# A two-layer graph network: the first two units' products set between the h W groups with W loaded first, and the last two blocks and the first aggregations put in another order

**Profiler page.** One profiled execution on the slowest core, in us unless ns is written; L12 is line 12 of the kernel. 1 busy time (PEld: TensorE's weight loads), 2 busy tenths in 40 slices (PEclk: granted clock), 3 DMA queues, 4 the chain that ended last, 5 costly groups with the idle time before them and its releaser, 6 DMA issues.

```text
span 595.5 us, 8989 instructions
## 1 busy us (share of the span) xinstructions
PE 527.2 (89%) x2992; PEld 308.9 (52%) x2992; DVE 455.1 (76%) x586; ACT 453.7 (76%) x379; POOL 33.2 (6%) x64
## 2 busy tenths in 40 slices
PE   7998889989797989798989899798989899687996
PEld 7843335545454545363545455454545455365885
DVE  6577968897786888687889798788888894455883
ACT  3377959998979697887898789979889892436660
POOL 3100000000000000000000000000000001001111
PEclk8799999999999999898999899999999999897999
DMA  8028518999999999999999999999999999741111
GB/s 307 3 100 273 106 36 183 223 219 212 225 196 226 194 200 210 212 185 234 201 233 220 210 236 198 228 209 229 204 231 216 216 203 185 212 141 63 45 44 35
DMA packets 300263, 108.76 MB, mean 183 GB/s; under 512 B 284720, under 2 KB 295360, under 8 KB 297680
## 3 DMA queue, kind: packets, MB, share of 16 engines
q1 hardware_dynamic: 300208, 108.45, 85.1%
q10 hardware_dynamic: 32, 0.01, 0.0%
HBM read 30.81 MB, written 6.32 MB: 62 GB/s over the span
## 4 chain that ended last, share of the span: by engine, by line
SPq 36%; PE 20%; DMA 12%; ACT 11%; DVE 10%; issue 10%; POOLq 0%; POOL 0%; DVEq 0%; ACTq 0%
SPq L305 15%; SPq L313 13%; DMA probs_hi_t<-probs_hi 9%; PE ps_relu L859 9%; PE ps_q L796 4%; ACT logits L548 3%; DVE probs_lo L1019 3%; ACT probs_hi L556 3%; SPq L323 2%; PE ps_q L772 2%; SPq L275 1%; DMA hidden_in<-hidden_scratch 1%; ACT ps_relu L540 1%; SPq L297 1%; DMA x<-in_x 1%
## 5 line engine op out<-in xcount | busy, mean ns | idle before, releaser
L796 PE MATMUL ps_q<-h_w_split,probs_hi_t 128*128 128x512 f16 x1024 | 250.9, 390 | 43.5 <-DMA probs_hi_t<-probs_hi 41.9
L796 PEld LDWEIGHTS ps_q<-h_w_split,probs_hi_t 128*128 128x128 f16 x1024 | 94.9, 100 | 162.2 <-issue 37.2
L540 ACT ACTIVATE ps_relu<-dst_rows,src_bias 128x2048 f32<-128x2048 f32 x63 | 124.0, 1968 | 56.9 <-DVE small L1010 56.7
L1010 DVE CUSTOM_DVE_ANT_0 logits<-ps_relu,adj_rows 128x2048 f32<-128x2048 f32 x48 | 110.0, 2291 | 46.8 <-PE ps_relu L782 44.9
L805 PE MATMUL ps_q<-h_w_split,probs_lo_t 128*128 128x256 f16 x1024 | 122.3, 273 | 0.7 <-DMA probs_lo_t<-probs_lo 0.6
L1019 DVE SCALAR_TENSOR_TENSOR probs_lo<-logits,small,probs_hi 128x2048 f16<-128x2048 f32 x48 | 112.7, 2349 | 6.0 <-ACT probs_hi L556 6.0
L805 PEld LDWEIGHTS ps_q<-h_w_split,probs_lo_t 128*128 128x128 f16 x1024 | 99.9, 98 | 25.5 <-DMA probs_lo_t<-probs_lo 2.7
L556 ACT ACTIVATE probs_hi<-logits,small 128x2048 f16<-128x2048 f32 x48 | 95.4, 1988 | 0.1
L548 ACT ACTIVATE logits<-logits,small 128x2048 f32<-128x2048 f32 x48 | 95.4, 1988 | 0.0
L859 PE MATMUL ps_relu<-hidden_split,mask_columns 128*128 128x512 f32 x256 | 62.8, 406 | 6.3 <-DVE hidden_split L1108 5.6
L859 PEld LDWEIGHTS ps_relu<-hidden_split,mask_columns 128*128 128x128 f32 x256 | 49.6, 195 | 18.2 <-DVE hidden_split L1108 6.3
(11 more groups left out here) (89 smaller groups left out, 322.5 us busy)
## 6 DMA issues: line engine op xcount, KB each, us to landing
adj_rows<-in_adj SPq DMA_DIRECT2D x16, 1024.0 KB, 6.3
dst_rows<-dst_scratch SPq DMA_DIRECT2D x4, 1024.0 KB, 5.6
x_all<-in_x SPq DMA_DIRECT2D x4, 512.0 KB, 6.8
x<-in_x SPq DMA_DIRECT2D x16, 128.0 KB, 2.5
x_scratch<-x SPq DMA_DIRECT2D x16, 128.0 KB, 2.0
hidden_scratch<-hidden SPq DMA_DIRECT2D x16, 128.0 KB, 2.2
out<-out_rows SPq DMA_DIRECT2D x16, 128.0 KB, 1.7
x_in<-x_scratch SPq DMA_DIRECT2D x1, 1792.0 KB, 8.3
```

The source lines that it names most:

```text
L540: nc.scalar.activation(R[:, :], rows, ACT.Relu, scale=(1.0 - SLOPE) / SLOPE, bias=src[:, bass.ds(u, 1)]).then_inc(relu_ready, 1)
L796: last = nc.tensor.matmul(ACC[parity][:, :], TA[:, e, b, :], H[:, h, b, :], start=(h == 0 and b == 0), stop=False)
L1010: nc.vector.tensor_tensor_reduce(out=logits_of(h, parity), in0=R[:, :], in1=ADJ[:, parity, :], scale=-1.0, scalar=3.0e38, op0=ALU.add, op1 ...
```

**Old kernel.**

| what | value |
|---|---|
| time, median of 3 runs | 596.38 us (595.22 to 596.96) |
| the profiled execution, its own time | 597.32 us |
| its span in the profile | 595.5 us |
| TensorE busy | 527.2 us, 89% |
| VectorE busy | 455.1 us, 76% |
| ScalarE busy | 453.7 us, 76% |
| q1, share of 16 DMA engines' span | 85.1% |
| DVE, slices 34 to 37 of 40 | 4 4 5 5 tenths |
| chain of waits, by engine | SyncE's queue 36%, PE 20%, DMA 12%, ACT 11%, DVE 10% |

**Reference program.**

```python
h = relu(layernorm(x))
ht = (h @ W0).reshape(N, 4, 256).transpose(1, 0, 2)      # W0: 256 x 1024
src = einsum('hnd,hd->hn', ht, a[:, :256, 0])
dst = einsum('hnd,hd->hn', ht, a[:, 256:, 0])
e = leaky_relu(src[:, :, None] + dst[:, None, :], 0.01) + adj[None]
x = x + einsum('hij,hjd->hid', softmax(e), ht).mean(axis=0)
h = relu(layernorm(x))
A = (adj != 0)
x = x + A @ (h @ W1 + b1) / sum(A, axis=0)[:, None]
```

**Modification.** The load of W is issued ahead of the four loads of x, and the largest |W|, the transposes of W and the products with `a` come ahead of x's transposes; six idle matmuls (`keep_warm(6)`) go. Group 0 of h W is put ahead of the score matmuls, group 1 between them. The whole work of unit 0's slot (its product, with the seed, logits, exponential and halves of later units) is put behind group 21 on every engine, that of unit 1's slot behind group 26; these products write bank 0, so groups from 17 on use banks 1 to 3 in turn. At the other end, the first part of the hidden rows is loaded in block 14 and no longer in block 15, the last block's residual sum and normalization come ahead of other hidden rows' work and of the column sums (`degree`), and the aggregation begins with part 0 on all four accumulators.

```diff
+        def bank_of(g):
+
+            return PW[g % 4 if g < 17 else 1 + (g - 17) % 3]
...
-            load_x(0)
-            load_x(1)
             sp.dma_start(WR[:, :, :], w0.rearrange("(k p) d -> p k d", p=P)).then_inc(w0_in, 16)
-            load_x(2)
-            load_x(3)
+            for g in range(4):
+                load_x(g)
...
-                if final(ib) and h == 0:
+                if isinstance(ib, int) and ib == NB - 2 and h == 1:
                     sp.wait_ge(probs_lo_ready, UNITS - 4)
+                    load_hidden(0)
+                if final(ib) and h == 1:
+                    sp.wait_ge(probs_lo_ready, UNITS)
                     sp.wait_ge(mask_in, 16 * NB)
-                    load_hidden(0)
-                if final(ib) and h == 2:
-                    sp.wait_ge(probs_lo_ready, UNITS)
                     load_hidden(1)
...
             load_hidden(2)
-            store_hidden(NB - 2)
             sp.wait_ge(unit_multiplied, UNITS - 3)
             sp.wait_ge(x1_stored, 16 * (NB - 2))
             sp.dma_start(X1R[:, 0:CH - 1, :, :], paired(x1_dram)[:, 0:CH - 1, :, :]).then_inc(x1_in[0], 16)
+            store_hidden(NB - 2)
             store_x1(NB - 1)
...
             a_columns()
-            h_relu(1)
             w_columns(0)
             w_columns(1)
+            w_high(0)
             h_columns(0)
+            h_high(0)
+            h_relu(2)
             h_columns(1)
-            w_high(0)
-            h_high(0)
             h_columns(2)
+            h_high(1)
             h_columns(3)
-            h_high(1)
-            act.wait_ge(sd_summed, 1)
-            nc.scalar.activation(SD[:, :], DSP, ACT.Copy).then_inc(sd_ready, 1)
             h_high(2)
-            act.wait_ge(src_transposed, 1)
-            nc.scalar.activation(
-                src[:, :].rearrange("p (c q h) -> p c q h", c=4, h=HEADS),
-                SRT.rearrange("p (q c r) -> p c q r", q=4, c=4)[:, :, :, 3 * HEADS:4 * HEADS],
-                ACT.Copy, scale=(1.0 - SLOPE) / SLOPE).then_inc(src_ready, 1)
             h_high(3)
...
-                    hidden_high(1)
                 if final(ib) and h == 3:
                     cast(0, 1, 1)
+                    h1_relu(ib - 1)
...
+                hw_high(20)
+                relu_term(4, 0)
+                hw_high(21)
+                exp(3, 3, 0)
+                slot_high(0, 0, 0)
+                hw_high(22)
+                hw_high(23)
+                slot_next(0, 0, 0)
+                for g in range(24, 27):
+                    hw_high(g)
...
+                slot_high(0, 1, 0)
+                slot_next(0, 1, 0)
+                for g in range(27, GROUPS):
+                    hw_high(g)
...
-            h1_relu(NB - 2)
             cast(1, 0, 2)
+            cast(1, 1, 3)
+            hidden_high(1)
             hidden_high(2)
-            cast(1, 1, 3)
             h1_relu(NB - 1)
             hidden_high(3)
...
             keep_warm(12)
             pe.wait_ge(a0_in, 16)
             nc.tensor.transpose(PGB[:, 0:2 * HEADS * FK], AR[:, :], ident[0:2 * HEADS * FK, 0:2 * HEADS * FK]).then_inc(a_turned, 1)
-            turn_h(0)
             pe.wait_ge(w0_in, 16)
             for half in range(2):
                 for h in range(2 * half, 2 * half + 2):
@@ -711,11 +739,10 @@
                             f = h * F + d * P
                             last = nc.tensor.transpose(R[:, c:c + P], WR[:, k, f:f + P], ident[:, :])
                 last.then_inc(w_turned, 1)
-            pe.wait_ge(a_ready, 1)
-            turn_h(1)
             pe.wait_ge(wt_ready, 1)
             pe.wait_ge(w_max_ready, 1)
             nc.tensor.transpose(MAXT, WM[:, 0:1], ident[:, :]).then_inc(w_max_turned, 1)
+            pe.wait_ge(a_ready, 1)
             pe.wait_ge(wt_ready, 2)
             for h in range(HEADS):
                 for k in range(FK):
@@ -726,14 +753,9 @@
             pe.wait_ge(w_max_found, 1)
             nc.tensor.matmul(MAXB, ident[0:1, 0:1].to_broadcast([1, P]), WM[0:1, 2:4],
                              start=True, stop=True).then_inc(w_max_spread, 1)
-            keep_warm(6)
+            turn_h(0)
+            turn_h(1)
             turn_h(2)
-            pe.wait_ge(wa_ready, 1)
-            scores(0)
-            scores(1)
-            turn_h(3)
-            scores(2)
-            scores(3)
...
-                if g == 0:
-                    pe.wait_ge(ht_ready, 4)
+                if g <= 2:
+                    pe.wait_ge(ht_ready, 3 if g < 2 else 4)
                 if pair == 0 and b % 4 == 0:
                     pe.wait_ge(h_hi_ready, b // 4 + 1)
                     pe.wait_ge(h_lo_ready, b // 4 + 1)
                 if b == 0:
                     pe.wait_ge(w_lo_ready, pair + 1)
                 if g >= 4:
-                    pe.wait_ge(hw_lo_ready, g - 3)
+                    pe.wait_ge(hw_lo_ready, g - 3 if g < 20 else g - 2)
                 i = 0
                 for left, right in ((0, 0), (0, 1), (1, 0)):
                     for k in range(FK):
-                        last = nc.tensor.matmul(PW[g % 4][:, :], HS[:, left, k, b * P:(b + 1) * P], WS[:, right, k, c],
+                        last = nc.tensor.matmul(bank_of(g), HS[:, left, k, b * P:(b + 1) * P], WS[:, right, k, c],
                                                 start=(i == 0), stop=(i == 5))
                         i += 1
...
                 multiply(u, k, ib, h, parity)
                 if h == 1 and past(ib, 2):
                     hidden(ib - 2)
+                if final(ib) and h == 3:
+                    transpose_h1(ib - 1)
                 multiply_low(k, h, parity)
-                if h == 3 and past(ib, 1):
+                if h == 3 and past(ib, 1) and not final(ib):
                     transpose_h1(ib - 1)
-            for g in range(GROUPS):
-                weigh(g)
-                if g == 0:
-                    src_columns()
-                if g == 2:
-                    spread_dst0()
-                if g % 5 == 0 and 1 <= g // 5 <= 4:
-                    seed(g // 5 - 1, g // 5 - 1)
-            pe.wait_ge(hw_lo_ready, GROUPS)
-            pe.wait_ge(w1_in, 16)
+            def prefix():
+                weigh(0)
+                pe.wait_ge(wa_ready, 1)
+                scores(0)
+                scores(1)
+                turn_h(3)
+                weigh(1)
+                scores(2)
+                scores(3)
+                weigh(2)
+                src_columns()
+                weigh(3)
+                weigh(4)
+                spread_dst0()
+                for g in range(5, 22):
+                    weigh(g)
+                    if 6 <= g <= 18 and g % 4 == 2:
+                        seed((g - 6) // 4, (g - 6) // 4)
+                pe.wait_ge(hw_lo_ready, NB + 1)
+                slot(0, 0, 0)
+                for g in range(22, 27):
+                    weigh(g)
+                slot(0, 1, 0)
+                for g in range(27, GROUPS):
+                    weigh(g)
+                pe.wait_ge(hw_lo_ready, GROUPS)
+                pe.wait_ge(w1_in, 16)
             def body(ib, parity):
-                for h in range(HEADS):
+                if isinstance(ib, int) and ib == 0:
+                    prefix()
+                for h in range(2 if isinstance(ib, int) and ib == 0 else 0, HEADS):
                     slot(ib, h, parity)
...
             split = [2 * hi for lo, hi in PARTS]
+            pe.wait_ge(hid_lo_ready, 1)
+            aggregate(0, 0, 0, split[0])
+            hidden(NB - 2)
+            for j in range(1, BUFS):
+                aggregate(j, j, 0, split[0])
+            transpose_h1(NB - 1)
             pe.wait_ge(hid_lo_ready, 2)
-            aggregate(0, 0, 0, split[1])
-            hidden(NB - 2)
-            aggregate(1, 1, 0, split[1])
-            transpose_h1(NB - 1)
+            aggregate(0, 0, split[0], split[1])
+            hidden(NB - 1)
+            for j in range(1, BUFS):
+                aggregate(j, j, split[0], split[1])
             pe.wait_ge(hid_lo_ready, 3)
-            aggregate(0, 0, split[1], split[2])
-            aggregate(1, 1, split[1], split[2])
-            aggregate(2, 2, 0, split[2])
-            hidden(NB - 1)
-            aggregate(3, 3, 0, split[2])
+            for j in range(BUFS):
+                aggregate(j, j, split[1], split[2])
...
-            x_stats(0)
-            x_stats(1)
-            x_norm(0)
-            x_bias(1)
             vec.wait_ge(w0_in, 16)
             nc.vector.tensor_reduce(WM[:, 0:1], WR[:, :, :], AX0.XY, ALU.max, apply_absolute_value=True)\
                 .then_inc(w_max_ready, 1)
-            x_stats(2)
+            x_stats(0)
             vec.wait_ge(w_max_turned, 1)
             link(nc.vector.tensor_reduce(WM[0:1, 4:5], MAXT, AX0.X, ALU.max))
             link(nc.vector.tensor_scalar(WM[0:1, 2:3], WM[0:1, 4:5], 1e-30, None, ALU.max))
             nc.vector.reciprocal(WM[0:1, 3:4], WM[0:1, 2:3]).then_inc(w_max_found, 1)
```

(156 more changed lines are left out.)

**Predicted.** The prediction took TensorE's idle time to bound the start's gain and the opening matmuls to limit the tail. From 596.4 us it took 6.5 for the start and 8 for the tail: 582 us, range 574 to 590.

**Effect.** New time over old: 0.9916, so faster.

The changed kernel takes 591.80 us (median of 6 runs, 588.86 to 593.81) where the kernel before takes 596.38 us (6 runs, 595.22 to 598.28): ratio 0.9916, 95% interval 0.9889 to 0.9943, so 5.0 us less (3.4 to 6.6). The profiled execution took 588.86 us, the fastest of the six; its span is 587.1 us. The profile of the kernel before is of an execution of 597.32 us, so the two profiles lie further apart than the medians.

What follows compares the result with a forecast made beforehand.

Steps and rivals of the forecast that it cites:

- 6.5 us from the start: Prologue and h W groups: 5 us from filling TensorE's idle time plus an estimated 1.5 from earlier W and shorter front.
- 8 us from the end: Tail: the last block's residual sum comes earlier, the opening matmuls then limit, and 8 us are gained.
- I count 5: h W groups: two slots among them fill TensorE's idle time, 5.5 us and 1.4 before unit 0's product; 5 us gained.
- the earlier W and the shorter front give an estimated 1.5 more: Prologue: loading W earlier and a shorter front gain 1.5 us, as the scores still have to be computed.
- whatever the first units gain is carried to the tail whole: Between groups and tail: waits run mostly through SyncE's transposes, so the first units' gain should reach the tail whole.
- 9 us earlier: Tail: with column sums and other hidden rows behind it, the last block's residual sum comes some 9 us earlier.
- the aggregation's own matmuls, which the prediction said stay: Tail: the aggregation itself, 46.09 us following the opening matmuls, stays as it is.
- The rival named ahead: Groups stall by two slots of 5 us and the tail still waits for the same transfers: 599 us; slower given 0.04.

**Why the prediction was wrong.**

**What was said and what came.** 582 us was forecast, 574 to 590; it came to 591.8 us. The direction was right; 14.4 us were counted and 5.0 came (3.4 to 6.6). The sum had two terms, 6.5 us from the start and 8 us from the end. Measured apart, the change at the end alone took 590.2 us where the kernel before took 598.1 (ratio 0.9889, 0.9817 to 0.9961), and the change at the start alone 600.2 us (ratio 1.0040, 1.0015 to 1.0066). In the profiles the end's gain is steadier than in these times: from the last product to the end of the span there are 76.1 to 77.3 us in the five kernels with the old end, and 69.7 and 69.8 in the two with the change's end, 6.3 to 7.6 us less. So the main cause of the outcome is that the reordered end carries the whole gain, some 6.6 us, and the reordered start takes some 2.4 us of it away.

**The step that failed: "I count 5".** The prediction bounded the gain of setting the first two units' products between the groups by TensorE's idle time, 5.5 us in the groups and 1.4 ahead of unit 0's product, and took it that filling the stretch from 80 to 90 us, where the other engines ran dry, would win most of it. The stretch was filled: TensorE busy 10.00 of 10 us, the DMA engines 0.75 where they had 0.00. But the bound was not the gain. The products stand behind group 21, and 4.1 of those 6.9 us lay ahead of it. Group 21 on TensorE, before and then after:

```profile
67.31 4.06 PE L772 MATMUL ps_q<-w_split,h_split 128*128 128x512 f16 x18 [0.61 <-DVE h_w_split L994]
```

```profile
70.07 1.47 PE L794 MATMUL ps_q<-w_split,h_split 128*128 128x512 f16 x6 [1.19 <-DVE h_w_split L1038]
```

From there to the product of unit 2, with the same groups and products between in another order, the kernel before needed 28.84 us (96.15 - 67.31), 2.8 of them idle, and the changed kernel 29.35 (99.42 - 70.07), 3.4 of them idle; the three other profiled kernels with the products between the groups have 29.35 or 29.36. So the interleaving, counted at 5 us gained, lost 0.5, and the other 2.8 us by which unit 2 is late were lost before group 21, to the late scores of the next step and to the order of the seeds. Two things were seen of the interleaving.

- The seeds are paced by other engines. A seed waits for the relu term, which waits for the logits of the unit before and stands among evictions, exponentials and halves on ScalarE. The old order put five groups between two seeds, 7.9 us apart, and TensorE waited for none of them in the prologue; the new one puts four, and it waited 2.49, 0.37, 2.14 and 1.01 us before those of units 1 to 4. The seeds of units 1 to 3 stand at 51.24, 57.28 and 65.11 us and stood at 50.47, 58.38 and 66.30, but at the last of them TensorE has 19 groups behind it and not 21. With x loaded first and the old prologue, but the new order of groups and slots, the seeds stood at 51.07, 58.40 and 66.23 us, unit 2 began at 100.55 us, and the time was that of the kernel before (ratio 1.0007, 0.9974 to 1.0040); part of that lateness was TensorE's clock, mean 0.83 from 50 to 60 us.
- Early products of units 0 and 1 release little. They came 13.5 and 6.0 us earlier, and the high halves' transposes that wait for them 10.4 and 6.8 us (78.64 for 89.03, 88.72 for 95.53). But units 2 and 3 need groups 16 to 31, and these come no earlier, since TensorE does the same work before them; unit 4's transpose in turn waits for unit 2's product, and started at 103.56 us where it had started at 101.31. The two transposed units ahead lay ready and nothing used them.

**The step "the earlier W and the shorter front give an estimated 1.5 more".** It went the other way. W came sooner: the first group started at 23.84 us and not at 32.49. But one group then stood ahead of the score matmuls and one between them, and those matmuls carry the path to the first logits. TensorE's timeline of the kernel after, the first group and the first scores:

```profile
23.84 2.74 PE L794 MATMUL ps_q<-w_split,h_split 128*128 128x512 f16 x6 [1.12 <-ACT h_t L486]
...
26.38 3.81 PE L724 MATMUL ps_relu<-h_t,wa_spread 128*128 128x512 f32 x8
```

The group took 2.74 us at the lower clock where it takes 1.46 at the higher one, the scores began at 26.38 us where they had begun at 24.74, and the pieces of the destination scores, which the first relu term needs, were spread over PSUM at 40.04 us where it had been 36.90. With the whole change at the start but the scores ahead of the groups again, the pieces stood at 36.00 us, unit 2 began at 96.87 us, and the kernel took 596.2 us beside 596.3 before (ratio 0.9994, 0.9957 to 1.0030): no loss could be measured any more. The start without interleaving was at ratio 1.0103 (1.0044 to 1.0163), so the late scores and the new order of the seeds cost without any interleaving. By the profiles the late scores are most of it: with the scores ahead again group 21 started at 67.52 us for 70.07, and at 67.31 before, though the pieces then stood 0.9 us earlier than before, so about 1.1 us is left to the order of groups and seeds. How the loss divides in time isn't settled, because TensorE's clock in the prologue also differs by profile: unit 2 began at 99.42 and 101.87 us in two kernels with the same start.

**The step that whatever the first units gain is carried to the tail whole.** There was no gain to carry, and the loss did not arrive whole: with the start alone, the high half of unit 52 was transposed 3.9 us later than before (435.92 against 432.04), of 5.7 us at unit 2; without the interleaving 2.9 of 4.3 us; in the full change's profile nothing was left of 3.3 us. With the scores ahead again that transpose came even 2.8 us earlier than before (429.26), though unit 2 had been 0.7 us later. So by unit 52 the profiles differ by some 3 us that the start does not explain; why was not tested, and how much of a gain at the start would arrive is open.

**The tail's 8 us: near in size, by other terms.** The end alone brought 6.6 us by its time (2.3 to 10.9) and 6.3 to 7.6 by the profiles. The residual sum of the last block was to come 9 us earlier. It follows the last product by 0.1 us now (517.56 against 517.45) where it followed by 8.3 us, as forecast. But the normalization behind it came only 4.8 us earlier, 524.51 for 529.30, because it waited 4.34 us for a store. The buffer of normalized rows is also that of hidden rows, so block 14's hidden rows must have left it first; their store, issued at 520.19 us, took 4.22 us, behind the load of x1, which the change moved ahead of it (1.8 MB, issued at 514.01 us, 10.0 us to landing). With the store issued first, the store took 1.79 us and the wait was 1.92 us. What the prediction did not count made up for it: the aggregation opens at 517.21 us and not at 520.86, since it needs one part of the hidden rows and no longer two, and the last block's hidden matmuls stand behind 6 of the opening matmuls and not behind 18. The later outputs so begin 21.2 us behind the last product and not 26.7, 5.5 us less. Another part is the aggregation's own matmuls, which the prediction said stay: all 256 were busy for 60.0 us in each of the three profiled kernels with the new end and for 62.8 to 63.1 in each of the five with the old one, where TensorE fell to its lower clock among them. In the two profiles here that shows as 43.82 us for the last 192 in place of 46.09, at a mean clock of 1.00 and not 0.66 from 540 to 550 us; in the other four with the old end it fell on earlier ones. In all, from the last product to the end of the span there were 77.3 us before and 69.7 after.

**The rival named ahead** had the groups stall by the slots and the tail win nothing, 599 us. The start alone lands near its time (600.2 us), but not by its way: from group 21 on, where the slots stand, only 0.5 us was lost. Its second half, a tail that wins nothing, fell.

**What to carry to other kernels.**

TensorE's idle time is only an upper bound on what an interleaving can win. Count first the part of it that lies where the work is put: here 2.8 of 6.9 us. Where a chain over other engines sets the distance of two instructions (7.9 us from seed to seed before, 6.0 to 8.2 after), count what stands between them before and after: with less work there, TensorE waits. An early result is worth something only if its user comes earlier too, so look for the first consumer that the change doesn't move: here unit 2, which needs all the groups. And when a large transfer is moved up in an issue queue, look at what small transfer now stands behind it and who waits for that.

**What the runs showed of the hardware.**

The aggregation's opening loses clock in the old end, and in the new one it doesn't. In all five profiled kernels with the old end the mean granted clock was 0.66 to 0.90 from 540 to 550 us; in all three with the new end it was 1.00 in every window from 500 to 570 us. The other fall, 0.83 to 0.86 from 510 to 520 us in the five, is not the aggregation's: it lies in the product of the last unit, whose 16 matmuls of the high half took 5.2 or 5.3 us behind a wait of 2.2 to 4.0 us for a transpose, where they take 3.6 otherwise. With the end alone changed the same fall came three units earlier, 0.83 from 490 to 500 us behind waits of 4.13 and 3.46 us, so it isn't what the new end removes; the full change's profile has a wait of 1.30 us there and no fall. The windows of the kernel before at both falls (5 us each):

```profile
510.00:515.00 5.00, 3.91 (x12) 1.54 (x13) 3.65 (x3) 2.71 (x3) 0.00 (x0) 0.72 0.88 197
...
540.00:545.00 5.00, 2.79 (x9) 1.74 (x9) 1.85 (x3) 3.27 (x6) 0.73 (x1) 0.79 0.04 14
545.00:550.00 5.00, 5.00 (x13) 3.89 (x14) 4.93 (x7) 5.00 (x8) 1.69 (x3) 0.53 0.17 56
```

And of the kernel after, the same stretch of its end:

```profile
535.00:540.00 5.00, 3.54 (x15) 2.53 (x15) 2.64 (x3) 3.82 (x6) 1.48 (x2) 1.00 0.08 28
540.00:545.00 5.00, 5.00 (x24) 4.14 (x23) 4.93 (x7) 5.00 (x7) 1.48 (x2) 1.00 0.13 39
```

Ahead of its fall at 540 us TensorE had waited 3.11 us for the last hidden rows (3.03 to 3.16 in the other four with the old end); with the new end the longest wait among the opening matmuls is 1.23 us. At 0.53 it carried 13 matmuls in 5 us, at 1.00 it carries 24, so the clock was near 1.2 GHz for nearly all of that stretch and is 2.4 GHz now. The Trainium skill, "TensorE: Matmul & The Clock Gate", section "What's actually happening", has these two levels, the lower one after idling; the trace agrees, as the 192 matmuls took 46.09 us with the fall among them and 43.82 without. But not each such wait is followed by a fall: at 520.86 us in the kernel before 12 matmuls took 3.02 us behind a wait of 2.49 us, and in the other four 4.60 or 4.61 behind 2.11 to 2.71. The two ends with their five and three profiles are the evidence; the clock alone was not varied.

The same 128 KB store landed in 4.22 us behind a load of 1.8 MB and in 1.79 us ahead of it, both from SyncE's queue. The Trainium skill, "DMA: Bandwidth & Descriptors", section "Queues, rings and completion order", says that on each DMA engine the descriptors of one issuing engine's row are consumed in ring order; the traces agree, for the store landed at 524.4 us (520.19 + 4.22), 0.4 us behind the load (514.01 + 10.0 = 524.0). One such store in each order is all there is, so a mere sharing of the DMA engines is not excluded.
